# Retention heads overlapped, gathers four tiles ahead, and first loads in parts, in a decoder layer on one core

## What was changed

In the heads the work of head h + 1 (keys, queries, values) is set between the scores and the output of head h, written out for every head in place of a loop; keys are kept whole in four buffers, banks are dealt out anew, the context's high part is written by ScalarE and its low part by GpSimd (VectorE did both), and the features are loaded one head's chunk at a time behind that head's first contexts. The gate weights and the first two feature tiles of the mix are loaded and split within the heads' block. The 24 semaphore clears of SyncE become one over a range and stand behind the first loads, and the last feature store of attention is waited for there. In the experts the first gate weights are loaded and split in three parts; the gathers have four buffers (in `rows`) and no wait for the ones before them, each buffer with a semaphore of its own, and VectorE's last 14 steps are written out.

```diff
-            def keep(b, k):
+            def keep(b, k, landed=True):
                 for tile in range(2):
                     sp.wait_ge(turned_lo, 2 * k + (tile + 1))
                     sp.dma_start(xt_dram[bass.ds(b, 1), :, :, :, tile * P:(tile + 1) * P].rearrange(
                         "b p l c s -> (b p) (l c) s"), turned[:, :, :, :].bitcast(F32).rearrange(
                         "p l c s -> p (l c) s")).then_inc(turned_kept, 16)
-                sp.wait_ge(turned_kept, 32 * k + 32)
+                if landed:
+                    sp.wait_ge(turned_kept, 32 * k + 32)
...
-        return s.numbers[-24:]
+        late = s.numbers[-24:]
+        assert late == list(range(late[0], late[0] + len(late)))
+        return [range(late[0], late[-1] + 1)], (turned_kept, 32 * (FIRST_TURNS + B - 1))
...
+        gw = keep.sb("gw", [P, 2, EC, E], F32R)
+        xs = keep.sb("xs", [P, 2, 2, EC, P], F32R)
         with Space(nc, "heads") as s:
-            ctx_raw = w_raw[:, 0:2, :]
-            ctx = s.sb("ctx", [P, 2, 2, 512], F32R)
+            ctx = xs[:, :, :, :, :].rearrange("p k l c n -> p k l (c n)")
+            k_full = w_raw
+            ctx_raw = [o[:, 4 * k:4 * k + 4, (RH - 1) * P:RH * P] for k in range(2)]
+            kT = gw[:, :, :, :].rearrange("p l c n -> p l (c n)")
             hw_raw = s.sb("hw_raw", [P, P])
             hw = s.sb("hw", [P, 2, P], F32R)
             decay = s.sb("decay", [P, 2, S])
-            k_full = w_raw[:, 2:4, :]
-            kT = s.sb("kT", [P, 2, N], F32R)
             qT = s.sb("qT", [P, 2, N], F32R)
             v = s.sb("v", [P, 2, 2, B, P], F32R)
-            masked = k_full[:, 0, :].rearrange("p (t s) -> p t s", t=2)
-            a32 = k_full[:, 1, :].rearrange("p (t s) -> p t s", t=2)
             a = s.sb("a", [P, 2, 2, S], F32R)
             ln_mean = s.sb("ln_mean", [P, 2])
             ln_half = s.sb("ln_half", [P, 2])
             ln_var = s.sb("ln_var", [P, 2])
             ln_rstd = s.sb("ln_rstd", [P, 2])
             xn = s.sb("xn", [P, 2, E])
+            masked = xn[:, 0, :].rearrange("p (t s) -> p t s", t=2)
+            a32 = xn[:, 1, :].rearrange("p (t s) -> p t s", t=2)
             KEPT = B - 1
+            LAST_HEAD = RH - 1
             bank = [s.bank(f"bank{k}") for k in range(8)]
             ln_bank = bank[4:6]
             k_bank = bank[0:2]
+            q_bank = bank[2:4]
             v_bank = bank[2:4]
-            q_bank = [bank[4], bank[5], bank[4], bank[5]]
             score_bank = bank[6:8]
-            o_bank = [bank[0], bank[1], bank[2], bank[3]]
+            o_bank = [bank[4], bank[5], bank[0], bank[1]]
             ctx_loaded = [s.sem(f"ctx_loaded{k}") for k in range(2)]
-            head_loaded = s.sem("head_loaded")
...
+            def overlapped(eng, first, both, last):
+
+                first()
+                for h in range(LAST_HEAD):
+                    both(h)
+                last(LAST_HEAD)
...
+                def load_ctx(h, n):
+                    if NB * h + n >= 2:
+                        sp.wait_ge(ctx_ready, NB * h + (n - 1))
+                    sp.dma_start(ctx_raw[n % 2], ctxT[bass.ds(h, 1), :, quarter(n)].rearrange(
+                        "h d (c n) -> (h d) c n", c=4)).then_inc(ctx_loaded[n % 2], 16)
...
+                load_hw(0)
+                load_ctx(0, 0)
+                load_ctx(0, 1)
+                sp.wait_ge(kept[0], kept[1])
+                load_turned(0, chunk_in[0])
+                load_ctx(0, 2)
+                load_ctx(0, 3)
+                load_decay(0)
+                for numbers in spent:
+                    sp.sem_clear(numbers)
+                for h in range(1, RH):
+                    sp.wait_ge(hw_ready, h)
+                    load_hw(h)
                     for n in range(NB):
-                        if n >= 2:
-                            sp.wait_ge(ctx_ready, NB * h + (n - 1))
-                        sp.dma_start(ctx_raw[:, n % 2, :], ctxT[bass.ds(h, 1), :, n * 512:(n + 1) * 512].rearrange(
-                            "h d n -> (h d) n")).then_inc(ctx_loaded[n % 2], 16)
-                        if first and n == 1:
-                            load_turned(0, first_in)
-
-                for number in spent:
-                    sp.sem_clear(range(number, number + 1))
-                load_head(0, True)
+                        load_ctx(h, n)
+                        if n == 1:
+                            load_turned(h, chunk_in[h])
+                    sp.wait_ge(decayed, 2 * h)
+                    load_decay(h)
+                sp.wait_ge(v_flipped, NB * RH)
+                sp.dma_start(w_raw[:, :, :], gate_w.rearrange("(c p) n -> p c n", p=P)).then_inc(gate_w_loaded, 16)
                 for h in range(1, RH):
-                    load_turned(h, rest_in)
-                with sp.Fori(1, RH) as h:
-                    load_head(h, False)
-                sp.wait_ge(ctx_ready, NB * RH)
-                sp.wait_ge(a_ready, 2 * RH)
-                sp.dma_start(w_raw[:, :, :], gate_w.rearrange("(c p) n -> p c n", p=P)).then_inc(gate_w_loaded, 16)
-                sp.wait_ge(gate_w_loaded, 16)
+                    sp.wait_ge(chunk_in[h], 32)
+                sp.wait_ge(k_done, NB * RH)
+                for k in range(2):
+                    sp.dma_start(xs[:, k, :, :, :].bitcast(F32), xT[:, :, :, k * P:(k + 1) * P].bitcast(F32)).then_inc(
+                        xs_in, 16)
+                sp.wait_ge(xs_in, 32)
...
+                def values(h, n):
+                    pe.wait_ge(k_full_ready, NB * h + (n + 1))
+                    if n >= 2:
+                        pe.wait_ge(v_ready, NB * h + (n - 1))
+                    else:
+                        pe.wait_ge(q_ready, NB * h + (n + 3))
+                    for q in range(4):
+                        last = nc.tensor.transpose(v_bank[n % 2][:, q * P:(q + 1) * P],
+                                                   k_full[:, n, q * P:(q + 1) * P], ident[:, :])
...
+                def output(h, more):
...
+                def first():
+                    keys(0, 0)
+                    keys(0, 1)
+                    ln_flips()
+                    keys(0, 2)
+                    keys(0, 3)
+                    pe.wait_ge(ln_ready, 2)
+                    for n in range(NB):
+                        queries(0, n)
+                    for n in range(NB):
+                        values(0, n)
+
+                def both(h):
+                    new = h + 1
+                    scores(h, 0)
+                    keys(new, 0)
+                    scores(h, 1)
+                    queries(new, 0)
+                    scores(h, 2)
+                    keys(new, 1)
+                    scores(h, 3)
+                    queries(new, 1)
+                    keys(new, 2)
+                    queries(new, 2)
+                    keys(new, 3)
+                    queries(new, 3)
+                    output(h, True)
+                    for n in range(NB):
+                        values(new, n)
+
+                def last(h):
+                    for n in range(NB):
+                        scores(h, n)
+                    output(h, False)
+
+                overlapped(pe, first, both, last)
...
+                def ctx_high(h, n):
+                    act.wait_ge(ctx_loaded[n % 2], 32 * h + 16 * (n // 2 + 1))
+                    if NB * h + n >= 2:
+                        act.wait_ge(k_done, NB * h + n - 1)
+                    nc.scalar.activation(ctx[:, n % 2, HI, :].rearrange("p (c n) -> p c n", c=4), ctx_raw[n % 2],
+                                         ACT.Copy).then_inc(ctx_hi, 1)
...
+                def decay_scores(h):
+                    dve.wait_ge(scored, NB * h + NB)
+                    dve.wait_ge(decay_loaded, 16 * h + 16)
+                    for kt in range(2):
+                        nc.vector.tensor_tensor(masked[:, kt, :], score_bank[kt][:, 0:S], decay[:, kt, :],
+                                                ALU.mult).then_inc(decayed, 1)
+                    for kt in range(2):
+                        dve.wait_ge(decayed, 2 * h + (kt + 1))
+                        nc.vector.tensor_scalar(a32[:, kt, :], masked[:, kt, :], -1.0, 1.0, ALU.mult,
+                                                ALU.max).then_inc(negated, 1)
+                    for kt in range(2):
+                        dve.wait_ge(negated, 2 * h + (kt + 1))
+                        nc.vector.tensor_tensor(a32[:, kt, :], masked[:, kt, :], a32[:, kt, :],
+                                                ALU.max).then_inc(a_full, 1)
...
+                def both(h):
+                    new = h + 1
+                    keys_low(new, 0)
+                    queries_low(new, 0)
+                    keys_low(new, 1)
+                    decay_scores(h)
+                    queries_low(new, 1)
+                    a_low(h, 0)
+                    a_low(h, 1)
+                    keys_low(new, 2)
+                    keys_low(new, 3)
```

(139 more changed lines are left out.)

289 lines of the change are left out of this document (150 added, 139 removed).

## The computation

```python
x = x + attn(_layernorm(x), ...)                    # 16 heads of 128
x = x + retention(_layernorm(x), ctx, ctx, Wh, wg_w, wo_w, gamma, beta)
x = x + moe(_layernorm(x), ...)                     # 16 experts, top 4, and a shared one

# retention: 4 heads of 128, S = 256 tokens
Q = einsum('bshd,hde->bshe', xh, Wh); K = einsum(..., kh, Wh); V = einsum(..., vh, Wh)
scores = einsum('bshe,bthe->bhst', Q, K) / sqrt(128)
A = maximum(abs((scores * Dn[None]).sum(axis=0)), 1.0)   # sum over the batch
O = einsum('hst,bthe->bshe', A, V).reshape(b, s, dim)
Y = (O - O.mean(-1)) / sqrt(O.var(-1) + 0.001) * gamma + beta
return relu(x @ wg_w) * Y @ wo_w

# experts
probs = softmax(h @ router_w.T); top_vals, top_idx = top_k(probs, 4)   # then normalised
routed = sum over the token's 4 experts of weight * (silu(h @ g) * (h @ u)) @ d
shared = silu(h @ sh_gate) * (h @ sh_up) @ sh_down
return routed + sigmoid(h @ sh_gate_w) * shared
```

## The kernel as it stood

| what | before |
|---|---|
| median of the runs | 2323.32 us |
| the profiled execution | 2321.41 us, its span 2319.5 us, granted clock 0.981 |
| PE busy | 2174.7 us (94%) |
| PE weight loads busy | 1918.6 us (83%) |
| VectorE, ScalarE, GpSimd busy | 60%, 42%, 20% |
| 1100 to 1140 us: PE busy, granted clock | 24.78 of 40 us, 0.79 |
| 1220 to 1260 us | 27.03 of 40 us, 0.83 |
| 1340 to 1380 us | 26.46 of 40 us, 0.79 |
| 2240 to 2320 us | 62.19 of 80 us, 0.90 |

### Its profile

How to read it: one execution, slowest core, us unless ns; L and a number is a source line. 1 busy time by engine, 2 the same in 40 slices (tenths; PEclk the granted TensorE clock), 3 DMA queues, 4 the chain that set the end, 5 groups by cost and what they waited for, 6 DMA issues and landing times. The chain is left out here.

```text
span 2319.5 us, 38646 instructions
## 1 busy us (share of the span) xinstructions
PE 2174.7 (94%) x13202; PEld 1918.6 (83%) x13202; DVE 1401.1 (60%) x2563; ACT 983.0 (42%) x2062; POOL 466.1 (20%) x458
## 2 busy tenths in 40 slices
PE   6999999999999999998677979999999999999987
PEld 4888888887888888887566759999999999999986
DVE  5666665556655666666576745426666666665555
ACT  3444444445444444444342231215666666664110
POOL 1222232222222232232004300720000000000333
PEclk8999999999999999999898989999999999999998
DMA  5233322222222211211514542856888888887566
GB/s 223 98 106 100 104 97 73 72 72 86 96 72 72 86 41 55 72 54 45 184 48 126 156 150 89 324 188 196 262 288 275 271 278 277 277 266 264 181 214 208
DMA packets 187297, 356.42 MB, mean 154 GB/s; under 512 B 9824, under 2 KB 119008, under 8 KB 177376
## 3 DMA queue, kind: packets, MB, share of 16 engines
q1 hardware_dynamic: 176992, 322.01, 42.2%
q0 software_dynamic: 10240, 33.56, 4.2%
HBM read 255.92 MB, written 91.23 MB: 150 GB/s over the span
## 5 line engine op out<-in xcount | busy, mean ns | idle before, releaser
L80 PE MATMUL attn_bank<-weights_w,weights_xt 128*128 128x512 f32 x768 | 310.2, 404 | 14.0 <-DVE attn_qk L674 5.1
L81 PE MATMUL attn_bank<-weights_w,weights_xt 128*128 128x512 f32 x768 | 304.1, 396 | 0.0
L82 PE MATMUL attn_bank<-weights_w,weights_xt 128*128 128x512 f32 x768 | 303.3, 395 | 0.0
L902 POOL TENSOR_TENSOR attn_rms<-attn_sums,all_neg_half 128x4 f32<-128x4 f32 x128 | 135.8, 1061 | 746.8 <-DVE attn_sums L670 746.8
L560 ACT ACTIVATE attn_probs<-attn_bank,attn_neg_max 128x256 f32<-128x256 f32 x256 | 119.3, 471 | 300.3 <-DVE attn_neg_max L693 300.3
L80 PE MATMUL moe_gate<-moe_hT,moe_g_w 128*128 (+1 forms) x736 | 208.1, 283 | 10.1 <-DVE moe_g_w L2246 10.1
L80 PE MATMUL moe_up<-moe_hT,moe_u_w 128*128 (+1 forms) x736 | 210.2, 286 | 0.0
L2064 POOL DMA_INDIRECT moe_got<-slot_out,moe_slot x64 | 67.6, 1057 | 704.5 <-DMA slot_out<-moe_y 609.6
L82 PE MATMUL moe_gate<-moe_hT,moe_g_w 128*128 (+1 forms) x736 | 208.4, 283 | 0.0
L81 PE MATMUL moe_gate<-moe_hT,moe_g_w 128*128 (+1 forms) x736 | 208.2, 283 | 0.0
L82 PE MATMUL moe_up<-moe_hT,moe_u_w 128*128 (+1 forms) x736 | 207.5, 282 | 0.0
(11 more groups left out here) (327 smaller groups left out, 5703.1 us busy)
## 6 DMA issues: line engine op xcount, KB each, us to landing
moe_d_raw<-in_w_down SPq DMA_DIRECT2D x48, 768.0 KB, 5.4
moe_g_raw<-in_w_gate SPq DMA_DIRECT2D x48, 704.0 KB, 4.8
moe_u_raw<-in_w_up SPq DMA_DIRECT2D x48, 704.0 KB, 4.6
moe_hT<-xt_scratch SPq DMA_DIRECT2D x32, 1024.0 KB, 5.7
weights_xt<-xt_scratch SPq DMA_DIRECT2D x31, 1024.0 KB, 6.5
slot_rows<-attn_zeros SPq DMA_DIRECT2D x24, 1024.0 KB, 8.6
moe_x_rows<-slot_rows SPq DMA_DIRECT2D x32, 512.0 KB, 5.2
slot_out<-moe_y SPq DMA_DIRECT2D x32, 512.0 KB, 6.6
```

The source lines that it names most:

```text
L80: nc.tensor.matmul(out, a_hi, b_lo, start=start, stop=False)
L81: nc.tensor.matmul(out, a_lo, b_hi, start=False, stop=False)
L82: return nc.tensor.matmul(out, a_hi, b_hi, start=False, stop=stop)
L902: nc.gpsimd.tensor_tensor(rms[:, n, :], sums[:, n, :], neg_half[:, 0:HG], ALU.pow).then_inc(rms_ready, 1)
```

## A guess before measuring

The prediction took TensorE, busy for 94% of the span, to bound the kernel. Savings of 34 us in its idle stretches plus 4 us from the clock made 38 us, giving 2285 us, between 2269 and 2302 us.

## Timing with the edit

Change in run time: -0.86%.

The changed kernel takes 2304.91 us, the median of four runs (2304.24 to 2305.43), beside 2325.91 us for the kernel before with the runs added then; the ratio is 0.9914, with a 95% interval of 0.9893 to 0.9935. That is 20 us less (15 to 25), where 38 were forecast, and 2304.91 us lies above the range of 2269 to 2302 us.

The account below looks back on a forecast made before the run.

Parts of the forecast that it names:

- The gathers, forecast at 13 us: Kernel end: without the landing between gathers, most of TensorE's 15.0 us wait for VectorE's products goes, 13 us.
- the clock: Gate and kernel end: less idle time means less time at the lower granted clock, another 4 us, an estimate.
- The heads, forecast at 10 us: Retention heads: next head's keys and queries behind the scores shrink score, bank and later context waits by 14 us, 10 taken.
- The gate, forecast at 7 us: Mix's gate: the 9.7 us wait for feature tiles goes, but normalised rows are ready no sooner, so 7 us.
- The first gate weights, forecast at 2.5 us: Before the experts: a third of the weights loaded and split first saves 2.5 of 10.1 us; the feature tile must still land.
- The start of the heads, forecast at 2 us: Start of the retention heads: first context comes perhaps 2 us earlier, since its loads stand before the clears.
- The other side: Heads: new order makes every head wait longer, 45 us lost against 30 won, 2338 us; chance 0.02 for slower by over 0.5%.

## Looking back

### Why the prediction was right on the tail and wrong on the total

**The main cause.** The kernel is faster because the gathers of the routed rows no longer wait for one another. With the gathers alone changed, the kernel took 2310.5 us where the kernel before took 2324.1 us, and the stretch from the last routed step to the last down product fell from 199.3 to 184.0 us, as with the whole change. With everything but the gathers changed, it took 2318.9 us and that stretch 199.8 us. Before, GpSimd issued the four gathers of a tile in about 5 us and then, eleven times, stood 2.7 to 7.3 us until they had landed. In VectorE's last steps this reached the sum of routed rows, for which VectorE waited 23.1 us before and not at all after. That sum stands ahead of the next step's products, and TensorE waited 15.0 us for these. With two buffers and no wait for the landing 11.3 of the 15.3 us were there, with four buffers all. Both of these kernels also have VectorE's last steps written out, and the 6.9 us of short stops between its adds are gone with it; how much of the gain is theirs, no run shows.

**The gathers, forecast at 13 us: the mechanism was right, and the size came out by two errors that offset each other.** The forecast took 13 of the 15.0 us of TensorE's waits. 4.4 us stayed, so 10.6 us of waits went, and about 4.7 us came with them, which fits the clock. The rows are: stretch, us, busy time of TensorE, of its weight loads, of VectorE, ScalarE and GpSimd with the number of instructions, granted clock, DMA share, GB/s. Before, and then after:

```profile
2240.00:2280.00 40.00, 31.58 (x197) 28.65 (x198) 20.89 (x30) 4.04 (x7) 17.31 (x16) 0.91 0.64 209
```

```profile
2240.00:2280.00 40.00, 40.00 (x287) 37.80 (x286) 26.88 (x39) 6.15 (x10) 12.76 (x13) 1.00 0.84 279
```

From 2303 us to the end of the kernel before the clock was 0.75. The prediction had booked the clock apart, as 4 us for the gate of the mix and the end of the kernel together.

**The heads, forecast at 10 us: this step failed.** The forecast was that work of the next head behind the scores shortens the waits of TensorE for score matrices, banks and later contexts by 14 us, of which 10 would be kept. From the first keys to the last output product the heads took 102.4 us in place of 100.0 us: 2.4 us lost where 10 were to be won.

The mechanism came true where it was looked for. From the first scores to the last output product 89.8 us became 80.2 us, and the waits for the score matrices 10.5 us became 2.8 us. About 2.7 us of this gain is work that had moved ahead of the first scores, so about 6.9 us is overlap. The prediction read the price from the waits of the four heads and counted nothing for the head that has none ahead of it.

From the first keys to the first scores 10.2 us became 22.2 us. Moved forward are one product of keys, two of queries and two groups of transposes, about 2.7 us at full clock by the durations of before (three times three matmuls every 0.23 us, and two times 0.3 us for the transposes). The other 9 us are loss. TensorE's waits there rose from 2.2 us (0.35, 1.49 and 0.34) to 7.6 us (3.6 for the third context, 2.3 for the queries, and four of 0.2 to 0.6 for queries and values), which is 5.4 us. The rest goes largely with the clock: thirteen matmuls of 512 columns behind those waits start about 0.43 us apart in place of 0.23 us, about 2.6 us by estimate.

In the old order queries and values stood between the second and third keys, and TensorE had work from 1129.0 us, though the third keys began at 1130.8 us. In the new one all four keys come first, and TensorE stood 3.6 us until 1130.1 us at the third, whose context was in flight beside the feature chunk. Then ScalarE stood 0.9 us at a context of head 1 and split it, which its order puts before the queries of head 0; TensorE waited 2.3 us for these. TensorE ran at the lower of its two levels, 1.2 GHz, to about 1133 us, and again from 1137 us behind that wait; its 512-column matmuls then show 0.63 us where they show 0.39 us at 2.4 GHz.

Two runs show how much of this lies in the queues. With four landing buffers, so that no context stood behind the chunk, the third keys came 4.8 us behind the first in place of 8.2 us, but the heads took 102.4 us from first keys to last output as before them: ScalarE then stood 2.3 us at head 1's context, and TensorE 3.5 us at the queries. With ScalarE's splits for head 1 moved behind the queries as well the heads took 97.1 us, where the five other traces with the new heads have 101.8 to 103.7 us. The kernel took 2300.2 us where the changed one takes 2304.9 us, a difference that is not clear of the spread between runs. Of those 5 us, 3.6 lie ahead of the first scores (18.6 us in place of 22.2) and 1.7 behind them. So the order of these two queues explains less than half of the 9 us. Some 5.7 us of loss stay in the first head, with 1.7 us for the chunk, 2.4 us of waits ahead of the transposes and more matmuls at the lower clock among them; no run takes these away.

**The gate, forecast at 7 us: less than half of it.** The wait of 9.7 us went as forecast, and the gate starts 3.7 us behind the last output product in place of 10.5 us. But the wait for the first gated product behind it grew from 3.3 us to 7.0 us. The prediction named the normalised rows as what would hold it up; it was VectorE's queue, where that product stands behind the split of output weights that land at 1236.3 us. The first output product keeps 2.7 us of 6.8. Putting the product ahead of the weights brought the flip 4.9 us nearer to the gate and nothing to the total (2303.7 us), since the second product stands there just the same.

**The first gate weights, forecast at 2.5 us: won and lost again.** The experts' first matmul comes 1.9 us nearer to the last product of routing weights, and their first down product 1.8 us later behind it. The up weights are issued last, at 1370.33 us in place of 1368.69 us, and are split from 1379.54 us, in the kernel before from 1377.96 us. So their delay of 1.6 us is there at the issue already, behind three issues of gate weights where there was one. TensorE waits 0.7 us for them, and 26 of its 36 gate matmuls run at the lower clock in place of 20 (starts 0.21 us apart against 0.12 us, some 0.5 us by estimate). The Trainium skill, DMA: Bandwidth & Descriptors, section "Issuing engines are not separate DMA queues", says that transfers started by ScalarE, SyncE or GpSimd all run on the same 16 DMA engines and interleave. The trace fits this without testing it: in the ten microseconds from 1372 us the DMA engines were busy for 0.89 of the time after and 0.86 before, so they had little room to make the late issue good.

**The start of the heads, forecast at 2 us: 0.5 us.** The first loads are issued 1.7 us earlier (1115.24 in place of 1116.93 us), and ScalarE begins to split the first context at 1119.8 us, where VectorE began at 1121.1 us. But the first keys start at 1121.9 in place of 1122.4 us: from the start of the split to the keys it is 2.1 us in place of 1.3 us, because the context now passes ScalarE (0.63 us) and then GpSimd (1.3 us), where VectorE took 0.43 us and 0.69 us.

**The other side.** The prediction's strongest case against the change was that contexts, which pass ScalarE, GpSimd and two buffers, would make every head wait longer, and that the heads would lose 45 us. They lost 2.4 us in all, in the first head and partly by such a wait (3.6 us); the later heads became faster.

**The total.** The forecast of 38 us (its terms as written add to 38.5) stands against 15.6 us in the traces: 12.4 us are missing in the heads, 4.3 at the gate, 2.4 at the first gate weights, 1.5 at the start of the heads, and 1.7 in the gathers and the clock together. The rest of the mix, for which nothing was forecast, lost 0.7 us, and 0.1 us came in the routed steps. The profiled executions differ by 16.1 us; the medians say 20 us, of which 4 us (1 to 8) came with the parts other than the gathers and could not be placed by the traces.

### What to carry to other kernels

An overlap of loop iterations has a first iteration with nothing to hide it: price the stretch from the first load to the first overlapped product by itself, with each load's place behind the large ones and with what the new order puts ahead in every engine's queue. Look in each queue for an instruction that waits for a transfer of the next iteration and has this iteration's work behind it; moving two such instructions of ScalarE, with two more landing buffers, took 5 us from the heads here, and the buffers alone took nothing. Where a wait is taken away, look for the next thing that the same consumer needs, and where the gathers on GpSimd feed such a consumer, give each a buffer and no wait for its own predecessors.

### What the hardware showed that was not expected

A context of 256 KB, issued 5 us behind two loads of 896 KB on the same queue, took 6.2 us from issue to use, where the first context, with no large load ahead of it, took 4.2 us (1115.62 to 1119.81 us); the changed kernel's loads of contexts took 5.1 us from issue to landing in the median between 1115 and 1140 us.

Waits of 2 to 4 us were paid twice here, as idle time and in the clock behind them. Behind the wait of 3.6 us TensorE was still at the lower clock, at which it had begun the heads, and a wait of 2.3 us behind six matmuls, the last four of them at full clock, was followed by the lower clock again; each 512-column matmul then took 0.43 us from start to start in place of 0.23 us for some microseconds. With the context earlier, the time at half clock came again after the next wait, at 1133.5 us, and the 3.4 us won at the third keys, counted from the first, had become 1.7 us at the first scores.
